# The second half of x is loaded from ScalarE's queue instead of SyncE's

### Which function is being tuned?

```python
x = L0_attn_x
xn = _layernorm(x, axis=-1)
x = x + _L0_attn_ref(xn, ...) + _L0_ffn_ref(xn, ...)     # causal attention, 16 heads of 8; block with top-2 of 8 experts
xn = _layernorm(x, axis=-1)
x = x + _L1_attn_ref(xn, ...) + _L1_ffn_ref(xn, ...)
return x
```

### Which lines change?

The step `load` on SyncE keeps the first half of x (tiles 0 and 1). ScalarE, at its own `load` step, issues the second half (tiles 2 and 3). The semaphores and those who wait on them stay the same, and so does the order of steps.

```diff
--- before.py
+++ after.py
@@ -869,7 +869,11 @@
                 if needed != table:
                     table = needed
                     eng.preload_act_table(table)
-                if kind == "clear_keys":
+                if kind == "load":
+
+                    tiles = x[0, :, :].rearrange("(t p) c -> p t c", p=P)
+                    eng.dma_start(x_in[:, 2:4, :], tiles[:, 2:4, :]).then_inc(x_loaded[1], 16)
+                elif kind == "clear_keys":
 
                     eng.wait_ge(made.sem, N_ROW_MADE)
                     clear_keys(step[1])
@@ -1416,8 +1420,7 @@
                 if kind == "load":
 
                     tiles = x[0, :, :].rearrange("(t p) c -> p t c", p=P)
-                    for n in range(2):
-                        eng.dma_start(x_in[:, 2 * n:2 * n + 2, :], tiles[:, 2 * n:2 * n + 2, :]).then_inc(x_loaded[n], 16)
+                    eng.dma_start(x_in[:, 0:2, :], tiles[:, 0:2, :]).then_inc(x_loaded[0], 16)
                 elif kind == "load_weights":
 
                     first = ATTENTIONS[0][1]
```

### What does the profiler show before the change?

The page is one execution under the profiler, slowest core; times in us unless marked ns, Lnnn a source line. Parts: engine busy times, 40 slices in busy tenths (PEclk is TensorE's granted clock), DMA queues, the critical chain, the costliest instruction groups (busy, mean ns, idle before and its releaser), DMA issues. The chain is left out here.

```text
span 191.4 us, 6981 instructions; the slowest of 8 cores (187.1 to 191.4 us)
## 1 busy us (share of the span) xinstructions
PE 178.2 (93%) x2989; PEld 104.8 (55%) x2989; DVE 123.2 (64%) x264; ACT 120.0 (63%) x152; POOL 65.6 (34%) x150
## 2 busy tenths in 40 slices
PE   7879979899999997999999999999997997999993
PEld 2217533454436363468687887899952532433552
DVE  2565989999999669756212132015356999998452
ACT  5945177856858976989695977950002846656960
POOL 5544052686458776215006340200010044111200
PEclk9966999999999999999999999999999999999999
DMA  3778604356623134350100000200000450000001
GB/s 72 112 222 213 121 26 123 90 170 171 202 79 102 45 98 119 115 168 3 38 3 3 0 9 33 82 3 7 3 0 0 113 137 12 3 7 12 9 3 31
DMA packets 12656, 13.22 MB, mean 69 GB/s; under 512 B 3656, under 2 KB 9600, under 8 KB 12560
## 3 DMA queue, kind: packets, MB, share of 16 engines
q1 hardware_dynamic: 11472, 11.84, 22.8%
q10 hardware_dynamic: 1152, 0.92, 1.9%
HBM read 6.93 MB, written 0.16 MB: 37 GB/s over the span
## 5 line engine op out<-in xcount | busy, mean ns | idle before, releaser
L642 DVE TENSOR_REDUCE neg_max<-psum 128x2 f32<-128x1024 f32 (+2 forms) x64 | 66.8, 1085 | 6.8 <-PE psum L1100 6.6
L935 ACT ACTIVATE probs<-psum 128x1024 f32<-128x1024 f32 (+1 forms) x64 | 56.6, 918 | 21.3 <-PE psum L1126 20.1
L1355 POOL TENSOR_SCALAR_AFFINE_SELECT probs<-probs 128x512 f32<-128x512 f32 x32 | 20.4, 642 | 35.0 <-ACT probs L935 34.8
L1147 PE MATMUL psum<-probs,v_ones 128*32 128x256 f32 (+3 forms) x384 | 31.8, 421 | 0.0
L1005 PE MATMUL psum<-expert_w_out,probs 128*32 128x128 f32 x1024 | 29.6, 273 | 0.0
L1005 PEld LDWEIGHTS psum<-expert_w_out,probs 128*32 128x32 f32 x1024 | 27.8, 110 | 1.0 <-issue 0.7
L831 DVE SCALAR_TENSOR_TENSOR acc<-psum,gate,acc 128x128 f32<-128x128 f32 x32 | 9.7, 346 | 27.6 <-PE psum L1005 27.5
L975 ACT ACTIVATE probs<-psum,col 128x512 f32<-128x512 f32 (+1 forms) x40 | 23.0, 650 | 3.9 <-PE psum L1012 2.7
L1126 PE MATMUL psum<-q_stack,k_stack 64*128 64x256 bf16 (+3 forms) x192 | 21.4, 291 | 2.4 <-DVE normed_h L526 1.4
L1096 PE MATMUL psum<-k_stack,q_stack 64*128 64x512 bf16 (+3 forms) x136 | 19.9, 316 | 2.1 <-DVE neg_max L642 1.1
L871 ACT ACT_TABLE_LOAD x12 | 15.4, 1283 | 2.8 <-issue 2.6
(11 more groups left out here) (165 smaller groups left out, 220.0 us busy)
## 6 DMA issues: line engine op xcount, KB each, us to landing
raw_in<-w_expert_in SPq DMA_DIRECT2D x8, 256.0 KB, 4.0
expert_w_out<-w_expert_out SPq DMA_DIRECT2D x8, 256.0 KB, 4.0
k_stack<-part SPq DMA_DIRECT2D x14, 128.0 KB, 2.7
q_stack<-part SPq DMA_DIRECT2D x10, 128.0 KB, 2.4
projs<-proj SPq DMA_DIRECT2D x1, 512.0 KB
q_stack<-k_stack SPq DMA_DIRECT2D x4, 128.0 KB, 3.4
k_stack<-part ACTq DMA_DIRECT2D x4, 128.0 KB, 3.3
win<-w_in SPq DMA_DIRECT2D x2, 256.0 KB, 3.3
```

Of the source, the lines that this page charges most:

```text
L642: eng.tensor_reduce(neg_max[:, q % 2, :, xs[0]:xs[-1] + 1, i], src, AX_X, ALU.max, negate=True).then_inc(vector_done.sem, 1)
L935: eng.activation(dst, src, ACT.Exp, scale=SCALE).then_inc(probs_ready.sem, 1)
L1147: ins = eng.matmul(sum_bank[COLUMN * c:COLUMN * c + V_COLS, q0:q1], v_ones[u][:, j, g // 2 * QH + c, col0:col0 + V_COLS], probs[:, order.s ...
L1355: eng.affine_select(out=diagonal, in_=diagonal, compare_op=ALU.is_ge, fill=no_chance, base=0, pattern=[[0, QH], [1, P]], channel_multiplie ...
```

### What were the times without the change?

| what | value |
|---|---|
| time, median of 3 runs | 193.8 us (190.84 to 212.9) |
| time of the profiled execution | 193.15 us |
| its span on the slowest core, core 7 | 191.4 us (the cores: 187.1 to 191.4) |
| mean granted TensorE clock on core 7 | 0.982 |
| TensorE busy | 178.2 us, 93% |
| VectorE busy | 123.2 us, 64% |
| ScalarE busy | 120.0 us, 63% |
| GpSimd busy | 65.6 us, 34% |
| VectorE's wait for the two halves of x | 3.3 us |

### What did the forecast say?

The prediction took the kernel's start to be bound by the load of x; the second half landing 1.6 us later gave 193.8 + 1.6 = 195.4 us, 8 times in 10 between 191.5 and 201.

### Did it help?

Run time went up by 5.7%.

| | before | after |
|---|---|---|
| median time | 191.64 us (10 runs) | 202.16 us (9 runs) |
| ratio to before | | 1.0569, 95% interval 1.0529 to 1.061 |
| time of the profiled execution | 193.15 us | 201.37 us |
| its span on the slowest core | 191.4 us, core 7 | 199.6 us, core 2 |
| mean granted TensorE clock of that core | 0.982 | 0.957 |

The change made the kernel 5.7% slower. The ten runs of before are the first three and seven taken beside the runs of after. Twelve runs of after are listed and nine are in its median; the other three took 202.27, 220.31 and 221.25 us. Ratios leave out the slow runs, those in which one die lagged at a lower clock or that took over 1.5% longer than the fastest of their kernel, but the medians of before and of the first experiment take in all runs.

A forecast was written before the change was run, and what follows sets the result against it.

The forecast's parts named there:

- everything hangs on the second half of x: At the start, everything up to the first attention scores needs all four tiles' statistics; second half landed by 5.22 us.
- nothing later gives a loss back: After the start, TensorE is 93% busy and has nothing to give back.
- each microsecond of lateness moves the end by about one: From load to kernel end, each microsecond by which the second half lands later costs about one microsecond.
- when the load is issued: At ScalarE's load step, the issue passes both key clears and begins near 3.7 us.
- lands 2.2 to 3.9 us later: Second half of x, from issue to landing: 2.2 to 3.9 us as before, so there at 5.9 to 7.6 us.
- 0.7 to 2.4 us late: Second half's landing against 5.22 us before: 0.7 to 2.4 us late, 1.6 us in the middle.
- taking 0.46 us of issuing off SyncE's other loads has no effect here: On SyncE at the start, 0.46 us less issuing ahead of its other loads, which nothing waits for: no effect.
- The rival that the prediction named: Issue passes only the running clear: 4.2 to 5.9 us late, about 199 us; after both clears, 202 us; no own chance.

The follow-up runs named there:

- the first experiment: Against the changed kernel, ScalarE issues the second half of x as its first instruction, ahead of key clears and weights; 192.43 us, ratio 0.9878 to before.

### Why was the prediction wrong?

The prediction was 195.4 us with a range of 191.5 to 201 us, within 2%: a loss of 1.6 us on the 193.8 us of three runs. The kernel took 202.16 us, 5.7% slower, a loss of 10.5 us on the 191.64 us of ten runs. What held: that everything hangs on the second half of x, and that nothing later gives a loss back (from the first to the last of the 12 transpositions of the row maxima, which TensorE makes for the attentions, it is 150.1 to 152.0 us on every core, before and after). That each microsecond of lateness moves the end by about one was too low a price: the two slowest cores show 8.07 us late and 8.2 us longer, but the same core 2 against itself had its normalisation 8.1 us later and an 11.4 us longer span. What also held is when the load is issued. The prediction asked whether the two key clears ahead of the load would hold its issue back, and from a transfer that began 0.07 us after an activation's start it put the issue near 3.7 us; it was 3.67 us, with both clears passed. The Trainium skill's page "TensorE: Matmul & The Clock Gate" (Architectural detail) gives ScalarE a queue of 8; the trace, with two passed, agrees as far as it goes.

The step that failed is the next one: "lands 2.2 to 3.9 us later". It took the time from issue to landing as a property of the load and carried it from 0.79 us, when the transfer engines were empty (busy 1% over the first 2 us), to 3.67 us, when they were not (busy 81% from then to 8 us). The half took 6.5 to 9.6 us there. The term "0.7 to 2.4 us late" measured 8.07 us on the slowest core (13.29 us instead of 5.22 us). A second step is doubtful with it: that taking 0.46 us of issuing off SyncE's other loads has no effect here. It brought two weight loads, rows (196 KB) and projs (512 KB), to 2.75 us and 3.22 us, both ahead of the half at 3.67 us, where before projs was issued at 3.73 us; no run separates this from the half's new place. A third term, the price of one microsecond per microsecond, left out TensorE's clock, which fell while TensorE waited.

The main cause is the place in the order of transfers, not the queue: the half now stands behind weights that SyncE issued before it, and took 6.5 to 9.6 us to land. From its issue to 8 us no packet of ScalarE's queue moved on the slowest core, while SyncE's transfers kept the engines 81% busy. With the load as ScalarE's first instruction, ahead of the weights, it landed in 2.9 to 3.8 us and the kernel took 192.43 us beside 192.75 us of before (ratio 0.988). With the load left at 3.67 us and SyncE's weights held back until it had landed, it landed in 2.2 to 3.4 us and the kernel took 195.73 us. With the load put back on SyncE's queue but behind rows and projs, it took 6.4 to 9.3 us to land and the kernel 201.75 us, about as slow as the change.

The Trainium skill's page "Trainium Kernel Development and Optimization" (Key Constraints) says that transfers issued from different engines run on the same 16 DMA engines and interleave, and that issuing from several saves issue time only. The runs agree on the queue: behind rows and projs, the half arrived at 13.00 us from SyncE's queue and at 13.29 us from ScalarE's, on the slowest cores. Packets of both queues side by side are seen on core 2 only from 8 us on.

The rival that the prediction named came near the measured time by luck. It priced an issue that waits for the clears at 199 us, or 202 us; the clears delayed nothing beyond 3.67 us, and with the weights held back under the same clears the kernel took 195.73 us.

The medians differ by 10.5 us, the two profiled spans by 8.2 us. The part beyond the landing is TensorE's clock. On core 2 TensorE was idle from 8 to 16 us and then ran at a granted clock of 0.50 (1.2 GHz of 2.4) until past 24 us; from the normalisation to the first transposed maxima it took 19.7 us, where the same core took 16.1 us before at a clock of 1.00: 8.1 us of landing and 3.6 us of clock. The slowest core of before had lost 2.7 us of clock itself (18.8 us), so the two slowest cores show only 8.2 us. That it is the clock is shown by a run of the kernel after with 56 instead of 15 matmuls on zeros ahead of the first transposition: on a core where the half landed only 9.2 us after its issue, but the clock stayed at 1.00, the same stretch took 16.1 us again. That kernel still took 203.72 us; on four cores TensorE then waited 1.88 to 2.25 us for a transfer of the maxima, and on all eight the rest took longer (152.1 to 155.8 us from the first to the last). So what the kernel after would take with its clock kept, no run shows.

### What carries over to other kernels?

The time from issue to landing in a row belongs to what was ahead of the transfer when it was issued. Before a load is moved to another queue, list the loads that will then be issued before it, whichever engine issues them, and look at how busy the transfer engines are in that stretch. What the critical path waits for should be issued first in time. Here a second queue did no harm where the load was that queue's first instruction (0.988 of the time before), and cost 5.7% where the queue's engine reached it only after the weights were under way. A late load costs more than its lateness if TensorE idles meanwhile and its clock falls: read the granted clock behind the wait too.

### What did the runs show of the hardware that was not expected?

A transfer on an otherwise empty queue did not start at once beside another queue's: issued at 3.67 us, its first packet moved after 8 us on core 2, while the other queue moved 386 packets. With the weights held back, the same transfer had moved its first packets by 5 us on all eight cores. The Trainium skill's page "DMA: Bandwidth & Descriptors" (Queues, rings and completion order) says that each engine takes turns between the queues it has work for, packet by packet. The trace shows both queues' packets side by side from 8 us on, but for the 4.3 us before that no turn of the new queue is seen, and on cores 0, 3 and 5 none before 7 us, although the other queue's packets took only 51 to 54% of the engines' time from 5 to 6 us; why it did not get one, no run here tells.

A load of 196 KB (rows) that reads one row of 1,568 bytes for all 128 partitions was not cheap: it alone let ahead of the half, the half landed after 4.0 to 4.7 us instead of 2.2 to 3.4 us.

The matmuls on zeros are not of one length: 15 of them took 6.29 us in the kernel after, 0.42 us each; with 32 they took 9.57 us, so the 17 further ones cost 3.3 us, 0.19 us each. The granted clock reads 1.00 over that whole stretch, so the rows do not tell the two lengths apart. A count that is to bridge a wait has to be sized with the shorter time.
